# Attention probabilities of layers 1 and 2 turned by VectorE and DMA instead of TensorE, and their value products in plain float32

**Profiler page.** How to read it: one execution, slowest core, us unless ns; L and a number is a source line. 1 busy time by engine, 2 the same in 40 slices (tenths; PEclk the granted TensorE clock), 3 DMA queues, 4 the chain that set the end, 5 groups by cost and what they waited for, 6 DMA issues and landing times.

```text
span 1653.2 us, 23778 instructions; the slowest of 8 cores (1646.6 to 1653.2 us)
## 1 busy us (share of the span) xinstructions
PE 1553.7 (94%) x8988; PEld 1319.5 (80%) x8988; DVE 1030.0 (62%) x1783; ACT 936.4 (57%) x1723; POOL 561.5 (34%) x506
## 2 busy tenths in 40 slices
PE   5999899999999999999999999999999999799997
PEld 4778887775888888888877878888888777688876
DVE  6237785624566676667755357777778865644553
ACT  2247783238666676667723467676777832355552
POOL 0246672120433343334311244343444411323220
PEclk9999999999999999999998999999999998889999
DMA  3500003220000000000032100000000021300002
GB/s 118 134 29 1 1 1 110 111 71 20 20 11 11 11 18 13 11 1 1 26 126 98 38 30 11 11 20 11 11 11 1 1 80 64 105 20 29 21 10 57
DMA packets 21072, 60.81 MB, mean 37 GB/s; under 512 B 3008, under 2 KB 4032, under 8 KB 20832
## 3 DMA queue, kind: packets, MB, share of 16 engines
q1 hardware_dynamic: 17808, 51.70, 10.5%
q10 hardware_dynamic: 3152, 7.61, 1.2%
HBM read 52.22 MB, written 7.08 MB: 36 GB/s over the span
## 4 chain that ended last, share of the span: by engine, by line
PE 76%; DVE 11%; ACT 7%; issue 4%; DMA 1%; POOL 1%; SPq 0%; ACTq 0%; DVEq 0%; POOLq 0%
PE pvb L704 12%; PE ptb L674 10%; PE pjb L439 5%; PE pjb L440 5%; PE pjb L441 5%; PE scb L439 4%; PE scb L441 4%; PE scb L440 4%; PE scb L654 3%; PE scb L656 3%; PE scb L655 3%; PE scb L715 3%; DVE negmax L1241 3%; PE scb L717 3%; PE scb L719 3%
## 5 line engine op out<-in xcount | busy, mean ns | idle before, releaser
L1393 POOL TENSOR_SCALAR probs<-probs,rinv 128x1024 f32<-128x1024 f32 (+2 forms) x312 | 295.9, 950 | 541.1 <-DVE rinv L1246 540.9
L1241 DVE TENSOR_REDUCE negmax<-scb 128x1 f32<-128x1024 f32 (+2 forms) x312 | 313.2, 1004 | 180.8 <-PE scb L656 132.9
L964 ACT ACTIVATE high<-ptb 128x512 fp32r<-128x512 f32 (+2 forms) x528 | 279.4, 572 | 199.0 <-PE ptb L674 197.0
L1254 DVE TENSOR_TENSOR low<-ptb,high 128x512 fp32r<-128x512 f32 (+2 forms) x528 | 326.2, 651 | 19.4 <-ACT high L964 17.1
L971 ACT ACTIVATE probs<-scb,negmax 128x1024 f32<-128x1024 f32 (+2 forms) x312 | 294.8, 945 | 52.6 <-DVE negmax L1241 51.3
L1350 POOL TENSOR_TENSOR wlow<-wraw,whigh 128x768 fp32r<-128x768 f32 x82 | 152.8, 1863 | 460.5 <-ACT whigh L808 460.4
L674 PE MATMUL ptb<-ident,probs 128*128 128x128 f32 x1992 | 274.3, 275 | 21.3 <-DVE low L1254 21.2
L674 PEld LDWEIGHTS ptb<-ident,probs 128*128 128x128 f32 x1992 | 233.2, 141 | 65.3 <-issue 32.2
L704 PE MATMUL pvb<-high,vop 128*128 128x256 f32 (+1 forms) x983 | 250.9, 293 | 6.6 <-DVE x L1265 3.2
L704 PE MATMUL pvb<-low,vop 128*128 128x256 f32 (+1 forms) x983 | 240.1, 282 | 0.0
L704 PEld LDWEIGHTS pvb<-high,vop 128*128 128x128 f32 x983 | 187.4, 191 | 9.4 <-issue 5.6
(11 more groups left out here) (166 smaller groups left out, 2566.3 us busy)
## 6 DMA issues: line engine op xcount, KB each, us to landing
wraw<-wq_in SPq DMA_DIRECT2D x24, 384.0 KB, 3.2
wraw<-wo_in SPq DMA_DIRECT2D x24, 384.0 KB, 3.8
wraw<-wk_in SPq DMA_DIRECT2D x20, 384.0 KB, 3.0
wraw<-wv_in SPq DMA_DIRECT2D x20, 384.0 KB, 3.1
x_mid<-x ACTq DMA_DIRECT2D x12, 512.0 KB, 5.6
probs<-x_mid SPq DMA_DIRECT2D x12, 512.0 KB, 5.3
x<-xT_in SPq DMA_DIRECT2D x6, 512.0 KB, 9.7
x<-mask_in SPq DMA_DIRECT2D x6, 512.0 KB, 5.9
```

The lines of the kernel that those rows point to most:

```text
L964: act.activation(split_of(high, kind, g, cols), bank_of(kind, g, b, cols), ACT.Copy).then_inc(S["high_done"], 1)
L1241: dve.tensor_reduce(negmax[:, g % COLS:g % COLS + 1], score_of(kind, g, t), AX.X, ALU.max, negate=True).then_inc(S["max_done"], 1)
L1254: dve.tensor_tensor(split_of(low, kind, g, cols), bank_of(kind, g, b, cols), split_of(high, kind, g, cols).bitcast(F32), ALU.subtract) \
L1393: pool.tensor_scalar(prob, prob, rinv[:, g % COLS:g % COLS + 1], 1.0, ALU.mult, ALU.mult) \
```

**Timings so far.**

- time, median of 3 runs: 1644.15 us (1641.74 to 1644.68)
- profiled execution, span of the slowest core: 1653.2 us
- busy: TensorE / VectorE / ScalarE / GpSimd: 94% / 62% / 57% / 34%
- bytes moved by DMA in the span: 60.81 MB, mean 37 GB/s
- chain that ended last, TensorE's share: 76%
- 512 KB of mask, SBUF side 4 KB pieces: issue to landing, median: 5.9 us
- 384 KB of weights: issue to landing, median: 3.0 to 3.8 us

**Reference program.**

```
def dense(x, w_qkv, b_qkv, w_o, b_o, rel_h=None, rel_w=None):    # layers 1, 2, 3; S = 1024 tokens
    q, k, v = heads(x @ w_qkv + b_qkv)                           # 12 heads of 64
    a = (q * 0.125) @ k.T                                        # [S, S] for each head
    if rel_h is not None:
        a = a + rel_h_term(q)[..., :, None] + rel_w_term(q)[..., None, :]
    a = softmax(a, axis=-1)
    return (a @ v) @ w_o + b_o
x = x + local(groupnorm(x)); x = x + dense1(groupnorm(x)); x = x + dense2(groupnorm(x)); x = x + dense3(groupnorm(x))
```

**Patch.** In kind 1 the TensorE transposes and the high and low parts are gone. VectorE transposes each scaled 128 x 1024 tile in 32 x 32 squares, within its partitions' groups of 32, into a ring buffer. For each group of four tiles SyncE then issues 16 transfers, SBUF to SBUF, one for each pair of source and target groups of 32 partitions; each moves 32 partitions x 8 runs of 512 bytes, 128 KB, so a group moves 2 MB. A group's transfers wait until those of the group before have landed. `group_values` then makes plain float32 products of 512 columns, even key tiles into the upper and odd ones into the lower 64 PSUM partitions. The values stay float32 (`vals`). The values' lag behind the scores grows from 4 to 7 steps; scores get a third double bank (the freed `ptb`); `sa` and `sl` shrink from three slots to two; output products that can start early are spread over steps 96 to 100. One table (`indT`) is loaded again in each layer, since it shares space with `sl`.

```diff
-BANKS = (1, 2, 2)
+BANKS = (1, 0, 2)
 TURN = (4, 2, 2)
-VALUE = (8, 4, 4)
-
-SCORES = (4, 2, 1)
+VALUE = (8, 7, 4)
+
+SCORES = (4, 3, 1)
 PROBS = (8, 3, 3)
 PROB_COLS = (3 * P, TOK, TOK)
-SPLITS = (8, 4, 4)
-SPLIT_COLS = (4 * P, TOK, TOK)
+SPLITS = (8, 0, 4)
+SPLIT_COLS = (4 * P, 0, TOK)
+
+RING = 3
+SQUARE = 32
+SQUARES = P // SQUARE
+MOVES = SQUARES * SQUARES
+GROUP = 4
+GROUPS_OF = TILES[1] // GROUP
+SET_RING = 2
 
 OUT_TILES = (4, 4, 2)
+VALUE_STEP = (2, GROUP, 2)
...
+EARLY = ({96: ((0, 0),), 102: ((0, 1),)}, {96: ((0, 0),), 98: ((0, 1),), 99: ((1, 0),), 100: ((1, 1),)})
...
-        sa = sb("sa", [P, 3, HALF], F32R)
-        sl = sb("sl", [P, 3, HALF], F32R)
+        sa = sb("sa", [P, SET_RING, HALF], F32R)
+        with ExitStack() as same:
+            indT = same.enter_context(nc.sbuf_tensor("indT", [GROUPS, C], F32))
+        sl = sb("sl", [P, SET_RING, HALF], F32R)
         ma = sb("ma", [P, 3, TOK], F32R)
         ml = sb("ml", [P, 3, TOK], F32R)
-        vop = sb("vop", [P, 2, QT, 2, 2, D], F32R)
+        vals = sb("vals", [P, 2, QT, 2, D])
         vt = sb("vt", [P, TOK])
         probs = sb("probs", [P, 3, TOK])
-        high = sb("high", [P, 4, TOK], F32R)
-        low = sb("low", [P, 4, TOK], F32R)
+        with ExitStack() as same:
+            high = same.enter_context(nc.sbuf_tensor("high", [P, GROUP, TOK], F32R))
+            low = same.enter_context(nc.sbuf_tensor("low", [P, GROUP, TOK], F32R))
+            vop = same.enter_context(nc.sbuf_tensor("vop", [P, 2, QT, 2, 2, D], F32R))
+        ring = sb("ring", [P, RING, GROUP * TOK])
...
+            if at == 4:
+                return ptb[:].rearrange("p a b -> p (a b)")
...
+        def out_half(kind, i, half, wide):
+            cols = value_bank(kind, i)[half * D:(half + 1) * D, 0, 0:wide]
+            return cols.rearrange("p (a t i) -> p a t i", a=SQUARES, t=GROUP) if kind == 1 else cols
+
+        def out_place(kind, e, n, at, wide):
+            cols = x[e * D:(e + 1) * D, n, 0, at:at + wide]
+            return cols.rearrange("p (t a i) -> p a t i", t=GROUP, a=SQUARES) if kind == 1 else cols
...
+        def flip_slot(group):
+            return 2 * group % RING
+
+        def key_slot(group):
+            return (2 * group + 1) % RING
+
+        def flipped_tile(g):
+            spread = ring[:, flip_slot(g // GROUP), :].rearrange("p (b t i) -> p b t i", t=GROUP, i=SQUARE)
+            return spread[:, :, g % GROUP, :]
+
+        def move_from(group, a, b):
+            blocks_of = ring[a * SQUARE:(a + 1) * SQUARE, flip_slot(group), :] \
+                .rearrange("p (k b c) -> p k b c", k=QT, b=SQUARES)
+            return blocks_of[:, :, b, :]
+
+        def move_to(group, a, b):
+            keys = ring[b * SQUARE:(b + 1) * SQUARE, key_slot(group), :].rearrange("p (k q) -> p k q", k=QT)
+            return keys[:, :, a * P:(a + 1) * P]
+
+        def moved_all(u, group):
+            return f"moved{group % 2}", u.at(f"moved{group % 2}", 16 * MOVES * (group // 2 + 1))
...
+            def move(u, group):
+                sp.wait_ge(S["flipped"], u.at("flipped", GROUP * (group + 1)))
+                if group:
+                    name, count = moved_all(u, group - 1)
+                    sp.wait_ge(S[name], count)
+                for b in range(SQUARES):
+                    for a in range(SQUARES):
+                        sp.dma_start(move_to(group, a, b), move_from(group, a, b)).then_inc(S[f"moved{group % 2}"], 16)
+
+            def dense_steps(u):
+                first = u.place("v", 2)
+                for s in range(u.tiles + 4):
+                    for i in range(first, u.place("o", 3) + 1):
+                        pair, half = divmod(i - first, 2)
+                        if s == 16 * (pair - 1) + (8, 16)[half] or s == 0 and pair == 0:
+                            weights(u, i)
+                    if s % GROUP == 1 and s > GROUP:
+                        move(u, s // GROUP - 1)
...
+                    if kind == 1 and g == 2:
+                        pe.wait_ge(S["v_done"], u.at("v_done", 2))
                     pe.wait_ge(S["exp_done"], u.at("exp_done", g + 1 - SCORES[kind]))
                     cols = slice(place * P, (place + 1) * P)
-                    q_high, q_low = sa[:, part % 3, cols], sl[:, part % 3, cols]
+                    q_high, q_low = sa[:, part % SET_RING, cols], sl[:, part % SET_RING, cols]
...
+                def group_values(group):
+                    head = group * GROUP // QT
+                    name, count = moved_all(u, group)
+                    pe.wait_ge(S[name], count)
+                    pe.wait_ge(S["o_dve"], u.at("o_dve", group))
+                    if group * GROUP % QT == 0 and head % 2 == 0:
+                        pe.wait_ge(S["v_done"], u.at("v_done", head + 2))
+                    for kt in range(QT):
+                        half = kt % 2
+                        keys = ring[:, key_slot(group), kt * HALF:(kt + 1) * HALF]
+                        mm = pe.matmul(pvb[half * D:(half + 1) * D, 0, :], vals[:, head // 2 % 2, kt, head % 2, :], keys,
+                                       start=(kt < 2), stop=(kt >= QT - 2))
+                    mm.then_inc(S["value_ps"], 1)
...
-                def early_product(h):
-
-                    if h == 0:
-                        split_is_ready("o", 0)
-                        if kind == 0:
-                            pe.wait_ge(S["exp_done"], u.at("exp_done", u.tiles - 3))
+                def early_product(c, h):
+
+                    split_is_ready("o", c)
+                    if kind == 0:
+                        pe.wait_ge(S["exp_done"], u.at("exp_done", u.tiles - 3 * (1 - h)))
                     else:
-                        pe.wait_ge(S["exp_done"], u.at("exp_done", u.tiles))
+                        pe.wait_ge(S["exp_done"], u.at("exp_done", u.tiles - 2 + c))
                     for j in range(len(PAIR_STEP[kind])):
-                        if h == 0:
-                            pe.wait_ge(S["o_high"], u.at("o_high", j + 1))
-                        product(0, h, j, (0, 2) if h == 0 else (0,))
-
-                last_values = u.tiles + VALUE[kind] - 2
+                        pe.wait_ge(S["o_low"], u.at("o_low", j + 1))
+                        product(c, h, j)
+
                 for s in range(u.last_steps()):
-                    if kind < 2 and s in (u.tiles, last_values):
-                        early_product(0 if s == u.tiles else 1)
+                    for c, h in EARLY[kind].get(s, ()) if kind < 2 else ():
+                        early_product(c, h)
                     fill(s)
                     if s < u.tiles:
                         score(s)
-                    if 0 <= s - TURN[kind] < u.tiles:
+                    if kind != 1 and 0 <= s - TURN[kind] < u.tiles:
                         turn(s - TURN[kind])
                     g = s - VALUE[kind]
-                    if 0 <= g < u.tiles and g % 2 == 0:
+                    if kind == 1:
+                        if u.out_of(s) is not None:
+                            group_values(u.out_of(s))
+                    elif 0 <= g < u.tiles and g % 2 == 0:
                         values(g)
...
+                        act.activation(vals[:, n % 2, 4 * g:4 * g + 4].rearrange("p t e d -> p (t e d)"), bank,
+                                       ACT.Copy).then_inc(S["v_done"], 1)
+                        return
...
-                    act.wait_ge(S["turned"], u.at("turned", (g - PROBS[kind] + 1) * BANKS[kind]))
+                    if kind != 1:
+                        act.wait_ge(S["turned"], u.at("turned", (g - PROBS[kind] + 1) * BANKS[kind]))
+                    elif g >= PROBS[kind]:
+                        act.wait_ge(S["flipped"], u.at("flipped", g - PROBS[kind] + 1))
...
+                    if kind != 1 and 0 <= s - TURN[kind] < u.tiles:
                         turn(s - TURN[kind])
...
+                def flip(g):
+                    dve.wait_ge(S["scaled"], u.at("scaled", g + 1))
+                    group = g // GROUP
+                    if g % GROUP == 0 and group >= 2:
+                        dve.wait_ge(S["value_ps"], u.at("value_ps", group - 1))
+                    dve.transpose(flipped_tile(g), prob_of(kind, g, g % HT[kind])).then_inc(S["flipped"], 1)
...
-                        low_parts(s - TURN[kind])
+                        if kind == 1:
+                            flip(s - TURN[kind])
+                        else:
+                            low_parts(s - TURN[kind])
```

More of the change, by code:

```diff
@@ L127 @@
 RAISED = {
-    "params_in": by_kind(16, 16, 16), "mask_in": by_kind(16 * PAIRS, 0, 0), "rel_in": (0, 16, 0, 16),
+    "table_in": (16, 16, 16, 0), "params_in": by_kind(16, 16, 16), "mask_in": by_kind(16 * PAIRS, 0, 0), "rel_in": (0, 16, 0, 16),
     "xe_in0": by_kind(16 * 3, 16 * 3, 0), "xe_in1": by_kind(16 * 3, 16 * 3, 0),
@@ L142 @@
     "proj_ps": by_kind(12, 12, 6), "added0": by_kind(6, 6, 6), "added1": by_kind(6, 6, 0),
```

(107 more changed lines are left out.)

9 lines of the change are left out of this document (4 added, 5 removed).

**After the run.** The edit cost 2.2% of the run time.

The changed kernel takes 1682.29 us (median of 4 runs, 1681.1 to 1683.53) where the kernel before takes 1644.41 us (4 runs, 1641.74 to 1644.9). The ratio is 1.0223, with a 95% interval of 1.0179 to 1.0266: slower by about 38 us, where I had forecast 1585 us.

A forecast was written before the change was run, and what follows sets the result against it. The transfer was to replace TensorE as the limit: periods of about 15.0 and 14.0 us in layers 1 and 2 save 86 us, two layer ends cost some 8 us each, giving 1574, raised to 1585 us; range 1510 to 1700.

The forecast's parts named there:

- the forecast 86 us: Layers 1 and 2: shorter periods save 24 x 1.9 + 24 x 1.7 = 86 us over 24 groups each.
- TensorE would need 13.3 and 11.4 us for four steps instead of 16.9 and 15.7: TensorE, layers 1 and 2: 7.3 us of transposes and value blocks go, eight float32 products of about 3.7 us come.
- A group's transfer takes 13.5 us, bound by 16 issues of 0.61 us: SyncE's transfers: issues take 9.8 us, about 3 us follow until the last lands; estimated 13.5 us for a group.
- The period is half the sum of the transfer and of what lies between landing and next issue but one: Groups in layers 1 and 2: (13.5 + 16.4)/2 = 15.0 and (13.5 + 14.5)/2 = 14.0 us.
- The second term: Before a group's transfers: values two groups back, four steps, a maximum and a transpose; 16.4 us layer 1, 14.5 layer 2.
- The products in that term cost 3.7 us: TensorE's value products: eight float32 products of 512 columns, 0.93 us each, starting together across output partitions, cost about 3.7 us.
- Each layer's end waits some 8 us for a last transfer: Ends of layers 1 and 2: a new wait for a last transfer, some 8 us, twice.
- The strongest way to the slow side: Transfers: small pieces lag the issue, a group takes 18.5 us, kernel 1766 us; no own chance, slower overall 0.37.

**Why the prediction was wrong.**

All spans and stretches here are those of core 2 in the profiled execution: 1652.8 us before the change, 1680.5 us with it. A step handles one tile, the 128 queries of a head, and a group is four tiles.

**The main cause is a cycle, landing to landing, of two groups of four tiles, which took back everything that the change saves in layers 1 and 2.** The value products wait for the transfers; the scores behind them in TensorE's order wait for the products; the maxima and transposes on VectorE wait for the scores; the transfers two groups on wait for the last of these transposes. A turn is 33.3 us in layer 1 and 32.5 in layer 2, so four steps take 16.5 and 16.1 us. Before the change TensorE's plain work set 16.6 and 15.5. When the products read a buffer that is always ready, with all transposes and transfers still made, core 2 took 1570.9 us, against 1680.5 with the change. So the wait on the cycle is worth 110 us. That run lifted together three waits behind the products: that of the scores, that of the output's addition ahead of the maxima in VectorE's order, and that of the first transpose, which writes where the products read. Which of them would hold alone is not shown.

The steps of layers 1 and 2 together took 767 us where they had taken 762, so none of the forecast 86 us came. What makes the kernel slower than before stands outside them: the stretches behind these layers grew by 17 us and layer 0 by 10 us, and all else shrank by 4.

- *TensorE would need 13.3 and 11.4 us for four steps instead of 16.9 and 15.7.* In what it takes away and adds this was right in the main. The float32 products for the upper and lower half of the output partitions run side by side: eight take 3.65 us at full clock, 3.7 was forecast. The Trainium skill, "TensorE: Matmul & The Clock Gate", section "Part 3: Packing small matmuls — row/col tiling", says that matmuls on different tiles of the array run at once; this trace agrees with its 3.65 us. The 11.4 does not follow from the 15.7, from which taking 7.3 and adding 3.7 gives 12.1; it is the sum of the work alone. In the steps TensorE was busy for 13.8 and 12.6 us of four steps, part of that at the lower clock. But it no longer set the pace, so the 128 us of busy time saved bought nothing by themselves.
- *A group's transfer takes 13.5 us, bound by 16 issues of 0.61 us.* Right, and a little high: an issue took 0.617 us (median), the last landing 2.4, together 12.4; the mean was 13.0 us in layer 1 and 12.6 in layer 2. With 20 issues for the same bytes core 2 took 1737.5 us (from 1680.5). With 4 issues, in which each partition kept its own squares, it took 1615.5.
- *The period is half the sum of the transfer and of what lies between landing and next issue but one, and the latter is 16.4 us in layer 1 and 14.5 in layer 2.* **This is the step that failed.** The form of the sum was right: with 20 issues the transfer took 2.0 to 2.2 us more and the products behind it 0.4 us, and the period grew by 1.3 us. The second term was too small. It measured 20.3 us in layer 1 and 19.9 us in layer 2 on average. I had priced its four steps by TensorE's work, and that is not what paces them. The table below shows where the difference lies. After each release one step lasts a maximum (1.2 us), the exponential that waits for it (1.2) and the reciprocal (0.16) ahead of the next maximum on VectorE, about 2.64 us, against 1.9 us of TensorE's work in layer 2 and 2.4 in layer 1. Reads of new keys by VectorE add to that: two of them, 1.5 us together, came in twice in one turn of the trace. An additional maximum of 0.67 us per step made core 2 take 1735.0 us, although VectorE was idle for 31% of layer 2's steps (93.5 of 300 us). Much of that idle time is the same wait, seen from VectorE: 5.8 us at a stretch in one turn, until the value products were done.
- *The products in that term cost 3.7 us.* They cost 5.4 us on average in every second group, the one that waits for its landing, and 3.9 in the others: in one such group the granted clock was 1.00 before the wait and 0.72 over the products. As an estimate, 5.4 in place of 3.65 us in 24 turns is 42 us. With half the products left out core 2 took 1637.2 us.
- *Each layer's end waits some 8 us for a last transfer.* The size was right: the stretches behind layers 1 and 2 grew by 7.9 and 9.3 us. The place was right only in part, and no run isolates it. At layer 1's end TensorE stands idle for 4.3 us ahead of the products of the last group but one, until its transfer lands. The last group's products begin without a wait, and 2.1 and 3.9 us more go by in waits for VectorE's low parts of the output; at layer 2's end these three are 2.7, 2.8 and 3.9 us.
- *The strongest way to the slow side was a transfer of 18.5 us.* That was the wrong rival. The transfer was as forecast, and the danger lay in the other term of the same sum.
- Layer 0 was not in the prediction at all, and its steps took 9.6 us longer. With its third slot for the split queries given back they took 149.3 us, against 153.7 with two and 144.1 before: about half is the slots.

The second term of the sum, by its parts. Forecast is 3.7 us for the products, what is left of 13.3 and 11.4 us for four steps, and what is left of 16.4 and 14.5 us for a maximum and a transpose. Measured is the mean of every second turn of core 2, in which the products begin as soon as the transfers have landed:

| us | layer 1, forecast | measured | layer 2, forecast | measured |
|---|---|---|---|---|
| value products | 3.7 | 5.2 | 3.7 | 5.6 |
| four steps, until the fourth maximum begins | 9.6 | 12.5 | 7.7 | 11.9 |
| fourth maximum and last transpose | 3.1 | 2.4 | 3.1 | 2.4 |
| landing to next issue but one | 16.4 | 20.1 | 14.5 | 20.0 |

Put in numbers: with 20.3 and 19.9 us in place of 16.4 and 14.5, and 13.0 and 12.6 for 13.5, my sum gives periods of 16.6 and 16.3 us, which saves 24 x 0.3 in layer 1 and costs 24 x 0.6 in layer 2. With the 16 us of the two ends and layer 0's 9.6 the forecast would have been 1644 + 7 + 16 + 10 = 1677 us; 1682 were measured.

**What to carry to other kernels.**

When a change puts a long transfer between two uses of an engine that works in order, write down the whole cycle through the buffers, and price every link by the latency it has just after a release, engine by engine; the busy shares of a steady pipeline don't give that. Half of the turn is the period when two groups are in flight, so each microsecond in any link (an issue, a maximum, a product) cost about half a microsecond per group here, while work taken off TensorE elsewhere brought nothing. By the Trainium skill, "VectorE: DVE Perf Modes", section "The three transpose paths", VectorE's transpose gives a 4 x 4 grid of blocks turned independently, not one 128 x 128 transpose. In this kernel the moving between partitions that is left takes 16 transfers, 12.4 us for four tiles.

**What I had not expected of the hardware.**

- A transfer of 128 KB in 256 pieces of 512 bytes holds SyncE's queue for 0.617 us. Four of 512 KB in 1024 pieces each, one behind the other, hold it for 0.59, 0.68, 1.27 and 1.62 us, so issue time grew far less than the bytes. Sixteen of the first land within 12.4 us, four of the second within 9.7 us.
- After a wait of only 2.85 us TensorE was granted 0.72 over the next 6 us. In the steps of layers 1 and 2 the clock stood at 0.93 and 0.90 where it had been 1.00 with TensorE nearly always busy.
- VectorE transposes a 128 x 1024 float32 tile in squares of 32 in 1.235 us. Three of a group's four run beside ScalarE's exponential and cost nothing; the last stands in the chain with 1.16 us.
